# Row maxima of the attention scores carried inside the q stacks, and computed two batches ahead

### What is the reference?

```python
# x, ctx: (16, 128, 256); 16 heads of 16
Q = layernorm(x) @ Wq + bq;  K = ctx @ Wk + bk;  V = ctx @ Wv + bv      # split into heads
scores = einsum('bhqd,bhkd->bhqk', Q, K) / sqrt(16)
attn = softmax(scores, axis=-1)
out = einsum('bhqk,bhkd->bhqd', attn, V) @ Wo + bo
x = x + tanh(g_xattn) * out
x = x + tanh(g_ffn) * moe(layernorm(x))     # 8 experts, each takes its 33 best tokens of a batch
```

### What does the change do?

Each stack gets two more rows, 96 and 97. In `kst` they are ones, written once at the start by eight transfers. In `qst` they are the two parts of the negated row maxima, written for each batch by two transfers that ScalarE issues (`place_max`). The transposed scores then come with the maxima from one matmul per head with a contraction of 98 rows; the second matmul goes. The row scores, all four groups of maxima, and their turn are now those of batch b+2, all inside step b; before the first step, batches 0 and 1 are done.

```diff
+MASKED = ROWS + 2
...
-    qst = [b_(f"qst{u}", [ROWS, NH // 2, PT], BF16) for u in range(4)]
-    kst = [b_(f"kst{u}", [ROWS, NH // 2, PT], BF16) for u in range(4)]
+    qst = [b_(f"qst{u}", [MASKED, NH // 2, PT], BF16) for u in range(4)]
+    kst = [b_(f"kst{u}", [MASKED, NH // 2, PT], BF16) for u in range(4)]
-    mrow = [b_(f"mrow{r}", [P, P], BF16) for r in range(2)]
+    mrow = [b_(f"mrow{r}", [NH, 2, P], BF16) for r in range(2)]
...
# SyncE
+        sp.wait_ge(unit_rows_ready, 1)
+        for u in range(4):
+            for n in range(2):
+                sp.dma_start(kst[u][ROWS + n:ROWS + n + 1].rearrange("o h t -> o (h t)"), unit_rows[:]).then_inc(units_landed, 16)
...
+        load_stacks(sp, 0, 2)
         load_values(0, 0)
-        load_stacks(sp, 0, 2)
...
# ScalarE
-                need(act, st_done, NG * (b - 1))
-                act.activation(mrow[u % 2][0:NH, :], ps[0:NH, 6, 0:P], ACT.Copy).then_inc(mhi_ready, 1)
+                j, w = shift(i, u, -2)
+                need(act, mask_landed[w], 2 * 16 * (j + 1))
+                act.activation(mrow[u % 2][:, 0, :], ps[0:NH, 6, 0:P], ACT.Copy).then_inc(mhi_ready, 1)
+
+        def place_max(i, u):
+            b = 4 * i + u
+            if within(b, NB):
+                act.wait_ge(mrow_ready, b + 1)
+                for n in range(2):
+                    act.dma_start(qst[u][ROWS + n:ROWS + n + 1].rearrange("o h t -> o (h t)"), mrow[u % 2][:, n, :]).then_inc(mask_landed[u], 16)
...
         def step_b(i, u):
             weights(i, u, 0)
+            if not (is_known(i) and i == 0 and u == 0):
+                place_max(*shift(i, u, 1))
             high_o(*shift(i, u, -3))
             x2t_out(*shift(i, u, -4), 4, D)
             high_weights(i, u, 0)
             weights(i, u, 1)
             high_weights(i, u, 1)
             weights(i, u, 2)
-            row_max(*shift(i, u, 1))
             high_weights(i, u, 2)
             weights(i, u, 3)
+            row_max(*shift(i, u, 2))
             high_weights(i, u, 3)
...
# VectorE
+        low_max(0, 0)
+        for g in range(NG):
+            maxima(0, 1, g)
         dve.wait_ge(small_landed, 16 * 6)
...
-        low_max(0, 0)
-        maxima(0, 1, 0)
-        maxima(0, 1, 1)
+        low_max(0, 1)
...
             inverse_o(*before, 1)
             summed = sum_o(*before, 1)
-            maxima(*ahead, 2)
+            maxima(*further, 0)
             norm_o(*before, 1, summed)
             low_o(*out_)
-            maxima(*ahead, 3)
+            maxima(*further, 1)
             inverse_o(*back, 0)
             summed = sum_o(*back, 0)
+            maxima(*further, 2)
+            norm_o(*back, 0, summed)
+            maxima(*further, 3)
+            residual(*out_)
             row_stats(*routed)
-            norm_o(*back, 0, summed)
-            low_max(*ahead)
-            maxima(*further, 0)
-            residual(*out_)
-            maxima(*further, 1)
+            low_max(*further)
...
# TensorE: scores_t
                 if g == 0:
-                    pe.wait_ge(mrow_ready, b + 1)
+                    pe.wait_ge(mask_landed[u], 2 * 16 * (i + 1))
                 need(pe, exp_done, NG * b + g - 1)
                 for h in range(GH):
-                    at = ps[:, g % 2, h * P:h * P + P]
-                    pe.matmul(at, stacked(kst, u, g, h), stacked(qst, u, g, h), start=True, stop=False)
-                    ins = pe.matmul(at, head_row[:, GH * g + h, :], mrow[u % 2][:], start=False, stop=True)
+                    ins = pe.matmul(ps[:, g % 2, h * P:h * P + P], stacked(kst, u, g, h, MASKED), stacked(qst, u, g, h, MASKED),
+                                    start=True, stop=True)
...
         scores(0, 0, 3)
         turn_maxima(0, 0)
+        pe.wait_ge(units_landed, 8 * 16)
...
-        scores(0, 1, 0)
-        scores(0, 1, 1)
+        for g in range(NG):
+            scores(0, 1, g)
+        turn_maxima(0, 1)
...
             scores_t(i, u, 0)
-            scores(*ahead, 2)
-            scores(*ahead, 3)
+            scores(*further, 0)
             turn_x2(*routed, 4, D)
             turn_o(*out_)
             scores_t(i, u, 1)
+            scores(*further, 1)
             values(*back, 0)
+            scores(*further, 2)
             scores_t(i, u, 2)
-            turn_maxima(*ahead)
             project_o(*out_)
+            scores(*further, 3)
             router_products(*routed)
-            scores(*further, 0)
             scores_t(i, u, 3)
-            scores(*further, 1)
+            turn_maxima(*further)
             values(*back, 1)
```

More of the change, by code:

```diff
@@ L169, in build @@
     eps = keep("eps", [P, 1], F32)
+    unit_rows = keep("unit_rows", [NH, P], BF16)
     table_of = keep("table_of", [P, 3], F32)
@@ L298, in build @@
     w_hi_ready, bo_ready, head_ready = (sem(n) for n in ("w_hi_ready", "bo_ready", "head_ready"))
+    unit_rows_ready, units_landed = sem("unit_rows_ready"), sem("units_landed")
+    mask_landed = [sem(f"mask_landed{u}") for u in range(4)]
     wq_lo_ready, wk_lo_ready, wv_lo_ready, wo_lo_ready = (sem(n) for n in ("wq_lo_ready", "wk_lo_ready", "wv_lo_ready", "wo_lo_ready"))
@@ L529, in _ @@
         pool.memset(ones[:], 1.0)
-        for r in range(2):
-            pool.memset(mrow[r][:], 0.0)
+        pool.memset(unit_rows[:], 1.0).then_inc(unit_rows_ready, 1)
         pool.memset(vparts[:, :, :, VW - 1:], 1.0).then_inc(consts_ready, 1)
@@ L786, in _ @@
         middle_v(NP // 2 - 1, 1)
+        place_max(0, 0)
         act.wait_ge(small_landed, 16 * 6)
         act.activation(tg[:], gates[:], ACT.Tanh).then_inc(gates_ready, 1)
+        row_max(0, 1)
         high_w(3)
+        place_max(0, 1)
         rounds(act, NB // 4, stage_b, tail=1)
@@ L1024, in maxima @@
                 dve.wait_ge(s_done, NG * b + g + 1)
-                dve.tensor_reduce(mneg[u % 2][:, GH * g:GH * g + GH], ps[:, 5 + g % 2, :].rearrange("p (h t) -> p h t", h=GH),
+                columns = mneg[u % 2][:].rearrange("p (h c) -> p c h", c=2)[:, g // 2, GH * (g % 2):GH * (g % 2) + GH]
+                dve.tensor_reduce(columns, ps[:, 5 + g % 2, :].rearrange("p (h t) -> p h t", h=GH),
                                   AX, ALU.max, negate=True).then_inc(max_done, 1)
@@ L1078, in low_max @@
                 dve.wait_ge(mhi_ready, b + 1)
-                dve.tensor_tensor(mrow[u % 2][LOW_AT:LOW_AT + NH, :], ps[0:NH, 6, 0:P], mrow[u % 2][0:NH, :],
+                dve.tensor_tensor(mrow[u % 2][:, 1, :], ps[0:NH, 6, 0:P], mrow[u % 2][:, 0, :],
                                   ALU.subtract).then_inc(mrow_ready, 1)
@@ L1382, in _, with stacked @@
         pe.transpose(ps[:, 7, 3 * KD:6 * KD], bias_rows[:, 0, :], ident[0:3 * KD, 0:3 * KD]).then_inc(bias_tr, 1)
-        def stacked(st, u, g, h):
+        def stacked(st, u, g, h, rows):
             c = g // 2
-            return st[u][:, GH * (g % 2) + h, c * S:c * S + S]
+            return st[u][0:rows, GH * (g % 2) + h, c * S:c * S + S]
         def scores(i, u, g):
@@ L1396, in scores @@
                 for h in range(GH):
-                    ins = pe.matmul(ps[:, 5 + g % 2, h * P:h * P + P], stacked(qst, u, g, h), stacked(kst, u, g, h),
+                    ins = pe.matmul(ps[:, 5 + g % 2, h * P:h * P + P], stacked(qst, u, g, h, ROWS), stacked(kst, u, g, h, ROWS),
                                     start=True, stop=True)
```

### What did one profiled run look like?

How to read it: one execution, slowest core, us unless ns; L and a number is a source line. 1 busy time by engine, 2 the same in 40 slices (tenths; PEclk the granted TensorE clock), 3 DMA queues, 4 the chain that set the end, 5 groups by cost and what they waited for, 6 DMA issues and landing times.

```text
span 414.4 us, 11171 instructions
## 1 busy us (share of the span) xinstructions
PE 380.0 (92%) x3802; PEld 362.7 (88%) x3803; DVE 298.4 (72%) x680; ACT 267.3 (65%) x495; POOL 176.8 (43%) x161
## 2 busy tenths in 40 slices
PE   2899976999999998779999999999999999999895
PEld 2799976888988987368999999999999999999795
DVE  6699977899888988687919376491937648291684
ACT  4389976888888888998535254453525446340795
POOL 3156676877777787646050402204040220400154
PEclk9999996899999999889999999999999999999899
DMA  7557999557757570002050323205032321100022
GB/s 234 164 157 214 270 261 259 152 160 208 195 163 201 159 241 30 28 0 104 16 188 2 106 98 101 101 21 181 0 104 98 101 101 39 62 1 0 25 91 89
DMA packets 39626, 48.95 MB, mean 118 GB/s; under 512 B 3534, under 2 KB 33452, under 8 KB 39596
## 3 DMA queue, kind: packets, MB, share of 16 engines
q1 hardware_dynamic: 37964, 46.99, 37.8%
q10 hardware_dynamic: 1632, 1.57, 1.4%
HBM read 34.79 MB, written 8.39 MB: 104 GB/s over the span
## 4 chain that ended last, share of the span: by engine, by line
PE 69%; DVE 14%; ACT 7%; issue 5%; DMA 2%; POOL 1%; DVEq 1%; SPq 0%; ACTq 0%; POOLq 0%
PE ps L1327 18%; PE ps L1331 17%; PE ps L1329 17%; DVE mneg L1025 5%; PE ps L1397 3%; PE ps L1666 2%; PE ps L1681 2%; PE ps L1589 2%; PE ps L1435 1%; PE ps L1436 1%; ACT yrow_hi L932 1%; DMA wraw<-in_L_xattn_Wk_dram 1%; ACT x2n L805 1%; PE ps L1498 1%; PE ps L1604 1%
## 5 line engine op out<-in xcount | busy, mean ns | idle before, releaser
L611 POOL TENSOR_TENSOR w_lo<-w1raw,w_hi 128x2048 fp32r<-128x2048 f32 x7 | 32.2, 4603 | 127.9 <-ACT w_hi L839 127.9
L586 POOL TENSOR_TENSOR p_lo<-p,p_hi 128x512 f16<-128x512 f32 x64 | 74.6, 1173 | 22.1 <-ACT p_hi L766 21.7
L896 ACT ACTIVATE h<-ps,const_t 128x528 f32<-128x528 f32 x64 | 44.9, 701 | 38.3 <-PE ps L1331 38.2
L1299 DVE TENSOR_SCALAR xsel<-ps,const_t 128x528 f32 (+1 forms) x16 | 12.3, 768 | 59.6 <-PE ps L1331 59.6
L1327 PE MATMUL ps<-h_hi,w_hi 128*128 128x264 f32 x256 | 52.8, 287 | 0.0
L1327 PE MATMUL ps<-xs_hi,w_hi 128*128 128x264 f32 x256 | 52.6, 283 | 0.2 <-ACT h L896 0.2
L1329 PE MATMUL ps<-xs_lo,w_hi 128*128 128x264 f32 x256 | 52.5, 284 | 0.0
L1331 PE MATMUL ps<-xs_hi,w_lo 128*128 128x264 f32 x256 | 52.5, 283 | 0.0
L1329 PE MATMUL ps<-h_lo,w_hi 128*128 128x264 f32 x256 | 52.1, 285 | 0.0
L1331 PE MATMUL ps<-h_hi,w_lo 128*128 128x264 f32 x256 | 52.1, 285 | 0.0
L1288 DVE TENSOR_TENSOR h_lo<-h,h_hi 128x528 fp32r<-128x528 f32 x64 | 45.4, 709 | 2.2
(11 more groups left out here) (199 smaller groups left out, 1055.5 us busy)
## 6 DMA issues: line engine op xcount, KB each, us to landing
w1raw<-in_L_ffn_w_dram SPq DMA_DIRECT2D x8, 1024.0 KB, 4.9
w2raw<-in_L_ffn_w_dram SPq DMA_DIRECT2D x8, 1024.0 KB, 5.5
vring<-vparts SPq DMA_DIRECT2D x8, 400.0 KB, 3.3
qk_scratch<-qparts SPq DMA_DIRECT2D x16, 192.0 KB, 3.0
qk_scratch<-kparts SPq DMA_DIRECT2D x16, 192.0 KB, 2.9
qst<-qk_scratch SPq DMA_DIRECT2D x16, 192.0 KB, 2.9
kst<-qk_scratch SPq DMA_DIRECT2D x16, 192.0 KB, 3.3
qst<-qk_scratch SPq DMA_DIRECT2D x16, 128.0 KB, 2.9
```

The source lines that it names most:

```text
L586: pool.tensor_tensor(p_lo[r][:, heads, :], p32[:, g], p_hi[r][:, heads, :], ALU.subtract).then_inc(plo_ready, 1)
L611: pool.tensor_tensor(w1_lo[:], w1raw[:], f32(w1_hi[:]), ALU.subtract).then_inc(w1lo_ready, W1_PIECES)
L896: act.activation(h32[m % 2][:], ps[:, 2 * (m % 2):2 * (m % 2) + 2, 0:HALF], ACT.Gelu, bias=b1_col(e, m)).then_inc(gelu_done, 1)
```

### How fast was the old version?

| | |
|---|---|
| time, median of 3 | 413.31 us (412.83 to 414.9) |
| profiled execution, its own time | 416.13 us |
| span in the profile | 414.4 us |
| PE (TensorE matmul) busy | 380.0 us, 92% |
| DVE (VectorE) busy | 298.4 us, 72% |
| ACT (ScalarE) busy | 267.3 us, 65% |
| POOL (GpSimd) busy | 176.8 us, 43% |
| loading of `kst` or `qst`, one issue to landing (medians) | 2.9 to 3.3 us |

### Faster or slower?

New time over old: 1.043, so slower.

The changed kernel takes 432.1 us (430.69 to 433.94, 4 runs) against 413.6 us before, a ratio of 1.043 with an interval of 1.039 to 1.047. The forecast was 410.0 us and "faster".

The account below looks back on a forecast made before the run. ScalarE, at about 5.8 us, was to bound attention steps of 5.85 us: 0.23 us over some 14 steps gains 3.2 us, the last two steps gain 1.5, the start costs 1.5. Predicted 410.0 us, range 406.0 to 415.0.

Parts of the forecast that it names:

- TensorE loses about 0.93 us per step and no longer sets the step.: Attention steps: dropping 16 of 32 transposed-score matmuls takes TensorE from about 5.75 to about 4.8 us per step.
- VectorE's work stays the same, so 5.45 us is the floor.: Attention steps: VectorE's unchanged 5.45 us per step limits the whole gain to 0.6 us a step.
- The step is the busiest engine's work plus a little: 5.85 us.: Attention steps: ScalarE, at about 5.8 us, takes over the limit; steps of 5.85 us against 6.08 us before.
- VectorE's wait for ScalarE's copy of the turned maxima: Attention steps: VectorE was expected still to wait for this copy after the change; no size given.
- Two issues cost ScalarE about 0.55 us.: Attention steps: of two transfers at 0.39 us each, one is mostly hidden behind a long activation, so 0.55 us for both.
- The maxima have a step to land, so they should not block.: Attention steps: the transferred row maxima have a step to arrive, so no wait for them was expected.
- Stacks have little room left: Attention steps: stacks are wanted almost half a step earlier than before, with little room left.
- Before the first step about 1.5 us more.: Before the first attention step: two more groups of maxima and the first transfers cost about 1.5 us.
- The last two steps carry no maxima and give about 1.5 us more: End of the attention: the last two steps, without maxima, gain about 1.5 us more.
- The stated way to the other side: Attention steps: issues cost ScalarE 0.8 us, it waits for turned maxima, late stacks hold row scores; steps 6.3 us, kernel 417 us.

### Why was the prediction wrong?

The main cause: the new order put VectorE's product of sums and inverses (`norm_o`, L1125) straight ahead of the last group of row maxima, in a ring of dependences that closes once per step, and there GpSimd's subtraction holds it: it takes up to 1.23 us where it needs 0.28 us. With that product moved behind the last maxima and nothing else changed, the kernel took 418.1 us and not 432.1; with it left in place but one of its two inputs kept in PSUM, so that no product takes over 0.29 us, it took 422.0 us. So about 10 of the 18.5 us go with the hold, and 14 with the product's place in the ring.

- "TensorE loses about 0.93 us per step and no longer sets the step." Right that it no longer sets the step, but the 0.93 us did not show: TensorE was busy 5.9 us per step after and 5.8 us before, as its clock was lower (0.85 in the mean of seven steps, against 1.00). With the product moved and the stacks loaded earlier the clock was at 1.00 and TensorE busy 5.1 us per step, 0.7 us less than before. What the trade is worth by itself is small: with the product moved, the kernel with one matmul and transfers took 418.1 us, the one with two matmuls 421.6 us, intervals that just do not meet.
- "VectorE's work stays the same, so 5.45 us is the floor." This step failed. The instructions stayed the same, 99 in seven steps, and their time did not: from 5.5 to 6.5 us per step. Most of that is the product, whose mean rose from 355 to 794 ns, two per step. Between 100 and 142 us it took 0.33 to 0.38 us each time in the old order, and in the new one 1.04 to 1.23 us in one of its two places. The hold was there in the old order as well, once at 1.22 us (at 84.79 us), but not step after step. A duration read from one order was taken as a constant of the instruction. The Trainium skill, SBUF — State Buffer, section "SBUF: two separate sides", tells of this as a port pair that VectorE and GpSimd share under "an exclusive lock, not a bandwidth split", taken by a VectorE instruction with two SBUF inputs (against a GpSimd instruction that reads SBUF) and held for a whole instruction. The trace agrees: 1.22 us with two inputs from SBUF, ending with GpSimd's 1.16 us subtraction, and 265 to 289 ns for all 32 with one input from PSUM.
- "The step is the busiest engine's work plus a little: 5.85 us." This step failed too, and it is the one that hid the other. The step was 7.15 us, with VectorE, the busiest, at 37.1 of the 42 us from 100 to 142 us, the hold included; ScalarE, which was to take over the limit, was busy 30.7 of them. In the new order last maxima, turn, ScalarE's copy, two activations, the issue of two transfers, the copy of the turned output, its low part and two groups of maxima follow on one another back to the next last maxima: 7.09 us in one turn read from the trace, from 105.04 to 112.13 us. Before, the turn stood in the middle of the step, and TensorE's wait for the last maxima ahead of it was 0.3 us at most, 2.5 us in eight waits between 93.9 and 142.5 us; after, it was up to 1.6 us, 7.3 us in six waits. VectorE's wait for ScalarE's copy of the turned maxima, which the prediction kept, went from 3.0 to 0.2 us in those 42 us; VectorE now waited 2.4 us for the copy of the turned output.
- "Two issues cost ScalarE about 0.55 us." Two took 1.15 us and left 0.70 us idle, so a size was off. That they stand in the ring was missed: with the transfers two activations later the kernel took 425.0 us, 7.1 us less. Yet without any transfers, with the second matmul back in the new order, it still took 426.5 us. They are a second part, and the parts overlap: none of these gains can be added to another.
- "The maxima have a step to land, so they should not block." Right in the steps: TensorE waited once, 0.8 us, for a transfer of maxima, at the start. "Stacks have little room left" was right and small: 1.1 us of waits, and 429.9 us with the stacks loaded earlier, a difference within the intervals.
- "Before the first step about 1.5 us more." It was 4.1 us from the earlier first exponentials to the later ones. The first transfers are issued at 61.76 us, and the first matmul that needs them starts behind 66 us. "The last two steps carry no maxima and give about 1.5 us more" was too much as well: from their first exponentials to the last they took 9.6 us, against 9.8 us before.
- The stated way to the other side, full cost of the issues, a wait for the turned maxima and late stacks at 417 us, named two links of the ring and not that they add up in one chain with VectorE's work.
- The clock, which the prediction did not mention, fell to half (1.2 GHz) behind stretches in which TensorE had waited: from 132 to 136 us it was busy 1.8 of 4 us, and from 136 to 140 us its granted clock was 0.50, where it was 1.00 before the change. In the mean from 66 to 166 us the clock was 0.78 against 0.95. Giving TensorE its matmuls back by doing each twice raised it to 0.88 and left 431.3 us; taking the product out of the ring raised it to 0.92 and gave 418.1 us. So in these runs it went with the waits, and raising it alone gained nothing clear of the intervals. How much of the 18.5 us runs through the slower clock was not separated.

What stays open is the last 2 to 3 us, with product and stacks moved (416.5 us, against 414.5 us for the kernel before beside it). In that trace the first exponentials still come 2.6 us later than before, while the attention is 1.6 us shorter; the two profiled executions have the same span, 414.4 us, so where the rest stands is not shown, and no run tried the start.

### What carries over to other kernels?

When an order in a software pipeline is changed, follow one turn of the dependences, across all engines, back to its own start, and add it up: the step is at least that long, however idle the engines are. A VectorE instruction with two SBUF inputs can take as long as the GpSimd instruction that it meets; its duration belongs to the order in which it was seen. Keep such an instruction off the last link to a wait, or give it one input from PSUM.

### What was not expected of the hardware?

The issue of a 4 KB transfer from 16 partitions took ScalarE's queue a median of 607 ns (510 to 1607), against 389 ns for a 256 KB load of the context from DRAM; an issue's cost did not go by bytes. And the product fell from a median of 735 to 277 ns by moving its second input, 8 numbers per partition, to PSUM.
